# ScalarE copies half of each gathered row into PSUM in a graph attention layer, and the first layer's rows get shorter

### What does this kernel compute?

```python
def gatv2(x, src, dst, Ws, bs, Wd, bd, attn):      # layer 1: 8 heads of 96; layer 2: 1 head of 768
    fs = (x @ Ws + bs).reshape(-1, H, D)
    fd = (x @ Wd + bd).reshape(-1, H, D)
    e = jax.nn.leaky_relu(fs[src] + fd[dst], 0.2)
    logits = jnp.einsum('ehd,hd->eh', e, attn)
    m = jax.ops.segment_max(logits, dst, num_segments=N)
    ex = jnp.exp(logits - m[dst])
    denom = jax.ops.segment_sum(ex, dst, num_segments=N)
    alpha = ex / denom[dst]
    out = jax.ops.segment_sum(alpha[:, :, None] * fs[src], dst, num_segments=N)
    return jax.nn.elu(out)
```

### What does the change do?

`logits` becomes `logits_copied`, for both layers. ScalarE copies the second half of a gathered row into the second bank of the visit's PSUM pair, before TensorE; TensorE's one-hot matmul of that half then adds onto it (`start=False`), and only the first half is added with the identity. VectorE's `join` is gone. Before the loop TensorE writes each pair's second bank once (`s_begun`). A gather waits for the matmuls of the visit eight before (and, in layer 1, for the copy of its linear parts) and no longer for `join`. In layer 1 all eight heads are reduced by VectorE with an accumulator each; ScalarE has no sums.

A row of layer 1's table has 776 columns, 768 features and 8 linear parts; ScalarE copies the linear parts into a new tile `R.lin`, which is added to `R.L` at the start of the softmax. The one and the negative are gone from the row: the aggregate gathers 768 columns and copies the eight weights beside them, which gives the denominators in eight columns after the features. `fd` and `at` have 768 columns. Layer 2's rows stay as they were. Both projections start three gathers, `BEGUN`, instead of 8 and 5.

The diff, cut to its core:

```diff
@@ first gathers
+BEGUN = 3
@@ project (and, with KD * D // width, finish_project)
-            first_gathers(nc, R, table, width, 0, GATHERED)
+            first_gathers(nc, R, table, width, 0, BEGUN)
@@ project: VectorE
-                linear(low, lambda h: outs[:, h, 0:hd], lambda h: outs[:, h, hd + 1:hd + 2])
-                nc.vector.tensor_scalar(outs[:, :, hd + 2:hd + 3], outs[:, :, hd + 1:hd + 2], -1.0, None, ALU.mult).then_inc(s_out, 1)
+                for h in range(heads):
+                    last = nc.vector.scalar_tensor_tensor(out=low[:, h, :].bitcast(F32), in0=outs[:, h, :], scalar=0.2, in1=at[:, h * hd:(h + 1) * hd],
+                                                          op0=ALU.mult, op1=ALU.mult, accum_out=lin[:, h:h + 1])
+                last.then_inc(s_out, 1)
+                dve.wait_ge(s_out, b + 1)
@@ logits: ScalarE
-            def sums(n, k):
-                act.wait_ge(s_part, n + 5)
-                for h in range(lone, heads):
-                    cut = zr[:, k, h * he:(h + 1) * he]
-                    last = nc.scalar.activation(cut, cut, ACT.Copy, accum_out=R.L[:, h, ds(n, 1)])
-                last.then_inc(s_sum, 1)
+            def copy(n, j, i):
+                act.wait_ge(s_g[j], i * 16 + 16)
+                act.wait_ge(s_part, n + 1)
+                nc.scalar.copy(psZ[j % 4][:, 1, 0:half], g[:, j, half:cols]).then_inc(s_copied, 1)
+                if heads > 1:
+                    nc.scalar.copy(R.lin[:, :, ds(n, 1)].squeeze(2), g[:, j, D:width]).then_inc(s_lin, 1)
...
+            act.wait_ge(s_begun, 1)
             with act.Fori(0, PAIRS) as i:
                 for s in range(2):
-                    spreads(i * 2 + s + 1, 1 - s, i + s)
-                    for k in range(4 if lone else 0):
-                        sums(i * 8 + s * 4 + k, k)
+                    t = i * 2 + s + 1
+                    copy(i * 8 + s * 4, s * 4, i)
+                    distances(t, 1 - s, i + s)
+                    copy(i * 8 + s * 4 + 1, s * 4 + 1, i)
+                    copy(i * 8 + s * 4 + 2, s * 4 + 2, i)
+                    one_hots(t, 1 - s)
+                    copy(i * 8 + s * 4 + 3, s * 4 + 3, i)
@@ logits: POOL
-                pool.wait_ge(s_z, n - RING + 1)
+                pool.wait_ge(s_mm, n - RING + 9)
+                if heads > 1:
+                    pool.wait_ge(s_lin, n - RING + 1)
@@ logits: VectorE
-            def join(n, j):
+            def reduce(n, j):
                 k = j % 4
                 dve.wait_ge(s_mm, n + 9)
-                own = psZ[k][:, 1, by_pe - half:half]
-                nc.vector.tensor_tensor(own, own, g[:, j, by_pe:width], ALU.add).then_inc(s_z, 1)
...
+                if heads > 1:
+                    for h in range(heads):
+                        lo, hi = h * he, (h + 1) * he
+                        last = nc.vector.scalar_tensor_tensor(out=zr[:, k, lo:hi], in0=psZ[k][:, lo // half, lo % half:lo % half + he], scalar=0.0, in1=at[:, lo:hi],
+                                                              op0=ALU.max, op1=ALU.mult, accum_out=R.L[:, h, ds(n, 1)])
@@ logits: TensorE
-                pe.wait_ge(s_part, n + 1)
-                for a, (lo, hi) in enumerate(cuts):
-                    nc.tensor.matmul(psZ[k][:, a, 0:half], spread[:, j // 4, k, :], R.fd[:, ds(b, 1), lo:hi].squeeze(1), start=True, stop=True)
-                pe.wait_ge(s_g[j], i * 16 + 16)
-                for a, (lo, hi) in enumerate(added):
-                    last = nc.tensor.matmul(psZ[k][:, a, 0:hi - lo], R.ident[:], g[:, j, lo:hi], start=False, stop=True, skip_group_check=True)
-                last.then_inc(s_mm, 1)
+                pe.wait_ge(s_copied, n + 1)
+                rows = R.fd[:, ds(b, 1), :].squeeze(1)
+                nc.tensor.matmul(psZ[k][:, 0, 0:half], spread[:, j // 4, k, :], rows[:, 0:half], start=True, stop=True)
+                nc.tensor.matmul(psZ[k][:, 1, 0:half], spread[:, j // 4, k, :], rows[:, half:cols], start=False, stop=True, skip_group_check=True)
+                nc.tensor.matmul(psZ[k][:, 0, 0:half], R.ident[:], g[:, j, 0:half], start=False, stop=True, skip_group_check=True).then_inc(s_mm, 1)
+            for k in range(4):
+                last = nc.tensor.matmul(psZ[k][:, 1, 0:half], spread[:, 0, k, :], R.fd[:, 0, half:cols], start=True, stop=True)
+            last.then_inc(s_begun, 1)
@@ edge_softmax: TensorE, then VectorE
+                if not summed:
+                    pe.wait_ge(s_whole, q + 1)
...
+            if not summed:
+                for q in range(VN):
+                    some = slice(q * VQ, min((q + 1) * VQ, NEAR_VISITS))
+                    nc.vector.tensor_tensor(R.L[:, :, some], R.L[:, :, some], R.lin[:, :, some], ALU.add).then_inc(s_whole, 1)
@@ aggregate: POOL, VectorE, ScalarE
-                    out=g[:, n % RING, 0:width], out_offset=None, in_=table,
+                    out=g[:, n % RING, 0:D], out_offset=None, in_=table,
...
-                rows = g[:, j * 2, 0:width].rearrange("p (h e) -> p h e", h=heads)
+                rows = g[:, j * 2, 0:D].rearrange("p (h e) -> p h e", h=heads)
+                nc.vector.tensor_copy(g[:, j * 2, D:D + heads], R.L[:, :, ds(v * 2, 1)].squeeze(2))
...
+                nc.scalar.copy(g[:, j * 2 + 1, D:D + heads], R.L[:, :, ds(v * 2 + 1, 1)].squeeze(2))
```

More of the change, by code:

```diff
@@ L445, in project @@
         rowsT = [c.sb(f"rowsT{s}", [P, KD, P]) for s in range(2)]
-        out = c.sb("out", [P, width])
-        high_, low_ = (c.sb(x, [P, width], FR) for x in ("high", "low"))
+        out = R.lin[:].rearrange("p h n -> p (h n)")[:, 2 * D:2 * D + width]
+        high_, low_ = (c.sb(x, [P, D], FR) for x in ("high", "low"))
         psT = [c.ps(f"psT{s}", [P, 2, BANK]) for s in range(2)]
@@ L510, in byhead @@
                 return t.rearrange("p (h e) -> p h e", h=heads)
-            outs = byhead(out[:])
+            outs, lin = byhead(out[:, 0:D]), out[:, D:width]
             nc.vector.memset(R.one[:], 1.0).then_inc(s_one, 1)
[L514 to L519, removed]
-            dve.wait_ge(s_b, 48)
[L521 to L535, removed]
+            dve.wait_ge(s_b, 48)
+            chain(nc.vector.tensor_scalar(R.at[:], at, 0.8, None, ALU.mult))
             with dve.Fori(0, NB) as b:
-                chain.loop(b, 4)
+                chain.loop(b, 3)
                 dve.wait_ge(s_store, b * 16 + 16)
@@ L557, in _ @@
                     own = dest[:, cut].rearrange("p (h e) -> p h e", h=hh)
-                    to, rest = high[:, some, 0:hd], low[:, some, 0:hd]
+                    to, rest = high[:, some, :], low[:, some, :]
                     chain(nc.vector.tensor_copy(to, own))
@@ L615, in logits @@
         dsts, s_d = R.dsts, R.s_dsts
-        zr = c.sb("zr", [P, 4, width])
+        zr = c.sb("zr", [P, 4, cols])
         psZ = [c.ps(f"psZ{k}", [P, 2, BANK]) for k in range(4)]
-        s_v, s_z = c.sem("v"), c.sem("z")
-        s_away, s_spread, s_mm, s_part, s_sum = (c.sem(x) for x in ("away", "spread", "mm", "part", "sum"))
+        s_v, s_away, s_spread, s_copied, s_mm, s_part = (c.sem(x) for x in ("v", "away", "spread", "copied", "mm", "part"))
+        s_begun, s_lin = c.sem("begun"), c.sem("lin")
         block = c.enter_context(nc.Block())
@@ L637, in _, with distances @@
             act.sem_inc(s_mm, 8)
-            def spreads(t, s, i):
+            def distances(t, s, i):
                 act.wait_ge(s_d[s], i * 16 + 16)
@@ L954, in _ @@
             chain = Chain(dve, s_v)
[L955 removed]
+            chain(nc.vector.memset(g[:, :, cols - 1:cols], 1.0))
             dve.sem_inc(s_mm, 8)
```

93 lines of the change are left out of this document (38 added, 55 removed).

### Where does the old version spend its time?

One profiled execution on the slowest core, in us unless ns is written; L12 is line 12 of the kernel. 1 busy time (PEld: TensorE's weight loads), 2 busy tenths in 40 slices (PEclk: granted clock), 3 DMA queues, 4 the chain that ended last, 5 costly groups with the idle time before them and its releaser, 6 DMA issues. The chain is left out here.

```text
span 3862.4 us, 72697 instructions
## 1 busy us (share of the span) xinstructions
PE 3497.6 (91%) x18522; PEld 2214.2 (57%) x18523; DVE 2321.7 (60%) x8037; ACT 1426.7 (37%) x4300; POOL 1325.8 (34%) x1316
## 2 busy tenths in 40 slices
PE   6979999779999898999767779998999996999998
PEld 4657777545555466777656654544557673444443
DVE  5359999978888757999989967511151233111111
ACT  0037777658888412222377743310010100000000
POOL 0036666547777006777566640000000000111111
PEclk9989999889999999999989999999999997999999
DMA  3258888748888428999677740015400008611245
GB/s 125 76 182 293 293 291 293 255 154 296 292 294 295 145 74 289 321 322 324 222 262 218 217 154 1 1 49 192 188 5 25 29 1 306 203 31 34 73 152 167
DMA packets 185752, 689.60 MB, mean 179 GB/s; under 512 B 32114, under 2 KB 54562, under 8 KB 185258
## 3 DMA queue, kind: packets, MB, share of 16 engines
q0 software_dynamic: 104624, 484.82, 38.6%
q1 hardware_dynamic: 80826, 203.07, 15.4%
q10 hardware_dynamic: 192, 0.25, 0.0%
HBM read 921.95 MB, written 40.51 MB: 249 GB/s over the span
## 5 line engine op out<-in xcount | busy, mean ns | idle before, releaser
L724 PE MATMUL l_psZ<-X,ident 128*128 128x396 f32 (+3 forms) x2656 | 807.1, 426 | 0.0
L667 POOL DMA_INDIRECT X<-fs,near_src x648 | 612.0, 944 | 318.6 <-DVE l_psZ L681 309.2
L724 PEld LDWEIGHTS l_psZ<-X,ident 128*128 128x128 f32 x2656 | 497.0, 190 | 185.4 <-issue 1.5
L721 PE MATMUL l_psZ<-fd,spread 128*128 x1328 | 450.4, 420 | 35.2 <-issue 35.1
L1010 PE MATMUL a_psO<-X,a_sel 128*128 128x396 f32 (+1 forms) x1328 | 458.4, 504 | 3.3 <-DVE X L964 3.2
L993 ACT ACTIVATE X<-X,L 128x99 f32<-128x99 f32 x1328 | 373.8, 365 | 85.7 <-DMA X<-fs,pair_src 83.8
L948 POOL DMA_INDIRECT X<-fs,pair_src x324 | 347.3, 1072 | 100.5 <-issue 97.6
L1010 PEld LDWEIGHTS a_psO<-X,a_sel 128*128 128x128 f32 x1328 | 236.9, 190 | 224.4 <-issue 71.8
L687 DVE SCALAR_TENSOR_TENSOR l_zr<-l_psZ,attn 128x99 f32<-128x99 f32 x1660 | 324.0, 255 | 0.2 <-issue 0.2
L694 DVE SCALAR_TENSOR_TENSOR l_zr<-l_psZ,attn 128x772 f32<-128x772 f32 x332 | 315.9, 952 | 0.0
L651 ACT ACTIVATE l_zr<-l_zr 128x99 f32<-128x99 f32 x996 | 270.2, 273 | 106.2 <-DVE l_zr L692 106.2
(11 more groups left out here) (516 smaller groups left out, 5271.9 us busy)
## 6 DMA issues: line engine op xcount, KB each, us to landing
ew_w<-in_L_ffn_w SPq DMA_DIRECT2D x276, 1152.0 KB
dsts<-near_rows SPq DMA_DIRECT2D x166, 128.0 KB
room<-in_L_ffn_w SPq DMA_DIRECT2D x8, 2304.0 KB
hw_w<-in_L_ffn_w SPq DMA_DIRECT2D x24, 576.0 KB
ew_b1t<-in_L_ffn_b SPq DMA_DIRECT2D x46, 288.0 KB
X<-fs,near_src POOLq DMA_INDIRECT x664, 5.3
H<-in_L_ffn_b SPq DMA_DIRECT2D x46, 192.0 KB
X<-in_x SPq DMA_DIRECT2D x2, 3456.0 KB
```

What stands on the lines that cost most here:

```text
L667: nc.gpsimd.indirect_dma_start(out=g[:, n % RING, :], out_offset=None, in_=fs, in_offset=bass.IndirectOffsetOnAxis(ap=R.near_src[:, n:n + ...
L721: nc.tensor.matmul(psZ[k][:, a, 0:half], spread[:, j // 4, k, :], R.fd[:, ds(b, 1), lo:hi].squeeze(1), start=True, stop=True)
L724: last = nc.tensor.matmul(psZ[k][:, a, 0:hi - lo], R.ident[:], g[:, j, lo:hi], start=False, stop=True, skip_group_check=True)
```

### What were the times without the change?

| | us |
|---|---|
| median of 3 runs | 3865.47 (3865.23 to 3866.54) |
| the profiled execution | 3864.15 |
| its span, first to last instruction | 3862.4 |

### What was expected?

Before the change TensorE, with VectorE as close, bounds layer 1's logits and TensorE layer 2's; POOL sets the aggregate. Terms -22 - 6.5 - 0.8 + 3 + 2 - 26 = -50 give 3815 us, range 3803 to 3842.

### What happened to the run time?

Faster: a run takes 1.1% less time than it did.

The changed kernel took 3820.77 us, median of its runs (3817.89 to 3825.29), against 3865.35 for the kernel before beside it: a ratio of 0.9885 (95% interval 0.9868 to 0.9902), so 1.15% faster. The profiled execution took 3817.89 us (span 3816.1), 46.3 less than that of before.

| stretch | before, us | after, us | difference | forecast |
|---|---|---|---|---|
| to the scope of the layer-1 logits | 244.17 | 238.87 | -5.3 | -6.5 |
| layer-1 logits | 505.99 | 485.11 | -20.9 | -22.8 |
| layer-1 softmax | 60.27 | 62.02 | +1.8 | +3 |
| layer-1 aggregate | 462.64 | 468.63 | +6.0 | +2 |
| to the scope of the layer-2 logits | 191.06 | 188.99 | -2.1 | -2.9 |

The account below looks back on a forecast made before the run.

Parts of the forecast that it names:

- Layer-1 visits: Layer-1 logits loop: eight VectorE reductions of 0.179 us set 1.43 us per visit instead of 1.498, -22 us; dropped ScalarE sums, -0.8.
- Three first gathers: Before the layer-1 logits: five gathers fewer ahead of the scope's end, -6.5 us (4 to 8).
- Softmax: Layer-1 softmax: three additions of 8 x 111 elements lead VectorE's chain, +3 us (between 1.07 and 3.2).
- Aggregate: Layer-1 aggregate, set by POOL: shorter product -1 us, VectorE's eight-column copy +3, together +2 us (-14 to +28).
- the nearest row: Aggregate's small copy, priced from three 1016-column copies beside a gather taking 1.02 instead of 0.95: 0.02 us per pair, +3.
- Layer 2: Layer-2 logits: POOL's gathers at 1.25 us become the bound instead of TensorE's 1.328, scope start 2.9 earlier, -26 us.
- TensorE's clock: Rival, both logits loops: idling TensorE drops from 2.4 to 1.2 GHz, up to +530 us, 4345 at worst; chance 0.07.
- a register's offset: Rival, layer-1 logits: register offsets in the eight reductions hold the step at 1.498 us, kernel 3837; chance 0.09.
- The rival on layer 2: Layer-2 logits: transfers land after 8.5 us, not 5.5, the loop stays at 1.33 us, kernel 3838; chance 0.13.
- The aggregate's rival: Layer-1 aggregate: VectorE's small copy holds up POOL for its whole length, +25 us, kernel 3840; chance 0.09.

### Why was the prediction right, step by step?

The forecast was 3815, the result 3820.77 and, again, 3818.26; the bounds of both logits loops were the ones forecast, and most terms were mis-sized by a few us in both directions. That the sum came so close is in part luck, since these misses cancel.

*Layer-1 visits* (-22 and -0.8; measured -20.9). The step of 8 x 0.179 is there, at 0.178, and taking one head away shows that VectorE bounds it. What the sum left out is the turn of the loop: 40 x 0.155 = 6.2 us, nearly all of the way from 8 x 0.178 = 1.424 to 1.444. That came back in part because the first reduction starts 4.8 us after the scope's start instead of 6.8. ScalarE's copies were taken at 0.6 and 0.25 and take 0.48 and 0.20; they lie in VectorE's shadow, so that this cost nothing.

*Three first gathers* (-6.5 in layer 1; -5.3, of which -0.3 is a projection that ended earlier in this trace). The five POOL steps were counted in full, but the end came 9.5 us after the last gather and not 8.2, because with so few gathers the projection's own stores end as late as they do. Undone alone it was 4.8. In layer 2, -2.9 was forecast for the scope and -2.1 measured.

*Softmax* (+3; measured +1.8). The three additions took 3.06, near the 3.2 worked out (in proportion to the 792 columns a pass would be 1.10 and not 1.07; it took 1.02). VectorE's preparation behind them got faster: the tensor_scalar that took 2.16 us beside POOL's memset in the kernel before (first three rows) now comes after it and takes 0.33:

```profile
750.06 2.12 POOL L832 MEMSET s_strip<- 128x2432 f16 x1 [15.20 <-POOLq L104]
750.23 2.16 DVE L856 TENSOR_SCALAR s_lost<-valid 111x384 f32<-111x384 f32 x1
752.25 0.29 POOL L834 CAST s_strip<-ident 128x128 f16<-128x128 f32 x1
...
723.94 2.12 POOL L808 MEMSET s_strip<- 128x2432 f16 x1 [13.70 <-POOLq L104]
723.98 3.06 DVE L821 TENSOR_TENSOR L<-L,lin 128x888 f32<-128x888 f32 x3 [0.93 <-PEq L104]
726.13 1.06 POOL L810 CAST s_strip<-ident 128x128 f16<-128x128 f32 x1
...
727.09 0.33 DVE L836 TENSOR_SCALAR s_lost<-valid 111x384 f32<-111x384 f32 x1
```

*Aggregate* (+2; measured +6.0). Here the step that failed is "the nearest row" for the small copy. The earlier trace rows show long copies beside a gather, and they barely hold it up; the copy's worst neighbour is POOL's memset at the start, which the sum didn't look at. The copy cost 6.6 us with 12 visits per turn and 12 in the changed kernel, not 3: 3.0 at the start, where it was held for 3.9, and 3.4 to 9 in the loop. That the stage lost only 6.0 is luck with another term: without VectorE's copy the aggregate takes 455.0, 6.1 less than before the change, where the sum had -1. TensorE's passes, of 388 columns instead of 396, start 0.328 us apart there in the median, 0.335 in the kernel before, which is 9 us over 1328 passes; so the narrower rows are the likely source, but they were not tested alone. The prediction had POOL alone set this loop, though the earlier trace rows has TensorE busy 457.57 of 458 us; the run without the product shows how close it stands, at 1.31 per gather under the loop's 1.39.

The rule of the Trainium skill ("SBUF — State Buffer", section "Who interferes with whom") that the prediction weighed was right in its mechanism, a copy between SBUF tiles and a POOL instruction shutting each other out: the eight columns beside the memset took 3.93 us. And the prediction was right that the loop would not pay the whole 25 us for it. The other half of the rule as the prediction gave it, that a two-input product should not hold POOL up, the runs don't bear out: without the product the aggregate was 25 us shorter. The prediction missed another sentence of that section of the Trainium skill: a VectorE instruction with two SBUF inputs contends with a GpSimd instruction that reads SBUF. That fits, and the run without the product bears it out, with no gather over 1.07 us where some took 1.68. The rows of the softmax above show the same with a POOL instruction that plainly reads SBUF: the cast took 1.06 us beside the three additions, 0.29 in the kernel before. Beside the memset, which only writes, the product took its normal 0.95.

*Layer 2* (-26 in all, of which the scope's start -2.9; measured -28.5 for the stage and -2.1 for the scope's start, together -30.6). POOL is the bound, at 1.25 as forecast: the step holds at half the bytes, and landing took 5.5 us in the median in this loop, as forecast. The term that was off is the pauses: three of 1.57 us were charged, and none came. That is 4.7 us, about the whole miss here.

*The rivals.* TensorE's clock stayed at 2.4 GHz in both loops, although TensorE idles in each visit of layer 1; once risen, it fell in the loops only in the run of 16 visits per turn, where TensorE stood still for some 5 us at a time, and for 3.4 us near the start of layer 1 in two others (12 visits with ScalarE's copy, and seven heads). VectorE kept 0.178 with a register's offset in each reduction. The rival on layer 2, that DMA would hold it at 1.33, falls with the run at half the bytes. The aggregate's rival came true in kind, at a quarter to a half of its price of 25 us.

### What carries over to other kernels?

Price a loop by the step of each engine, from start to start, and then ask at which step the next engine takes over: here moving adds from TensorE to ScalarE paid 0.05 and 0.08 us a visit, because VectorE and POOL stood that close behind. A DMA share of 0.95 is no bound by itself; halve the bytes and see. Look for every POOL instruction, memsets too, beside which a new SBUF copy of VectorE can fall, and let ScalarE make the copy where it has room.

### What did the runs show that was not expected?

- A VectorE loop of 16 visits (128 reductions) stalls for 4.9 us at each turn and loads its instructions again; one of 12 visits doesn't. The longer body cost 95 us.
- The turn itself cost 0.06 to 0.29 us in the other runs, and not in the order of the loop's length.
- POOL's pauses of 2.8 us from start to start, about every 141 us in the old layer-2 loop, are absent in the new one of layer 2 but for one of 1.86; in layer 1 three remain.
- An aggregate of unchanged instructions took 461.9 to 468.4 us, as the length of an earlier VectorE loop was changed.
- TensorE's granted clock fell to 1.2 GHz behind each stop of some 5 us, and stayed at 2.4 GHz through stops of a few tenths of a us in every visit.
